# Two graph-attention layers: order of the start, stride-0 columns, places of the x loads, GpSimd row arguments

**Profiler page.** One profiled execution on the slowest core, in us unless ns is written; L12 is line 12 of the kernel. 1 busy time (PEld: TensorE's weight loads), 2 busy tenths in 40 slices (PEclk: granted clock), 3 DMA queues, 4 the chain that ended last, 5 costly groups with the idle time before them and its releaser, 6 DMA issues.

```text
span 520.8 us, 4951 instructions
## 1 busy us (share of the span) xinstructions
PE 494.4 (95%) x1437; PEld 239.6 (46%) x1437; DVE 429.4 (82%) x867; ACT 235.0 (45%) x418; POOL 127.7 (25%) x100
## 2 busy tenths in 40 slices
PE   5889999999999999999999989999999999999990
PEld 4434454544445445555444434444444444444440
DVE  4879787899868898698977999899979999799323
ACT  3777666667866777766761121023102200113133
POOL 0399990004101140012300143013101120031111
PEclk9789999999999999999999999999999999999996
DMA  8999798889979899888630000101010001001100
GB/s 308 385 386 380 253 318 317 258 282 300 336 255 299 284 309 308 279 285 272 215 115 7 21 0 21 41 1 40 20 60 1 20 21 40 2 0 40 40 20 21
DMA packets 43976, 85.42 MB, mean 164 GB/s; under 512 B 3049, under 2 KB 3374, under 8 KB 43950
## 3 DMA queue, kind: packets, MB, share of 16 engines
q1 hardware_dynamic: 39504, 76.56, 43.6%
q10 hardware_dynamic: 4446, 8.56, 4.5%
HBM read 80.87 MB, written 4.23 MB: 163 GB/s over the span
## 4 chain that ended last, share of the span: by engine, by line
PE 88%; DVE 6%; DMA 2%; ACT 1%; issue 1%; POOL 0%; ACTq 0%; POOLq 0%; DVEq 0%
PE acc L1034 79%; PE turned L962 5%; DVE weights L776 3%; DMA adj_in<-in_adj_dram 2%; PE misc L1065 1%; DVE mask_t L686 1%; ACT mask L484 1%; PE misc L1053 1%; DMA mask_t<-in_L_gnn_b_dram 1%; DVE rows L807 0%; DVE agg L842 0%; DVE rows L799 0%; PE acc L989 0%; DVE stats L816 0%; ACT adj_in L558 0%
## 5 line engine op out<-in xcount | busy, mean ns | idle before, releaser
L1034 PE MATMUL acc<-weights,values 128*128 128x512 f32 x736 | 332.3, 596 | 1.5 <-DVE weights L776 1.5
L776 DVE SCALAR_TENSOR_TENSOR weights<-r_rows,factor_t,mask_t 128x1024 f32<-128x1024 f32 x184 | 237.0, 1320 | 38.6 <-PE acc L1034 35.7
L1034 PEld LDWEIGHTS acc<-weights,values 128*128 128x128 f32 x736 | 134.3, 191 | 145.2 <-issue 135.8
L484 ACT ACTIVATE mask<-adj_in 128x1024 fp8e4<-128x1024 int32 x128 | 128.4, 1048 | 6.8 <-DMA adj_in<-in_adj_dram 6.8
L1034 PE MATMUL acc<-mask_t,values 128*128 128x512 f32 x272 | 119.0, 592 | 0.0
L776 DVE SCALAR_TENSOR_TENSOR mask_t<-r_rows,factor_t,mask_t 128x1024 f32<-128x1024 f32 x68 | 88.5, 1349 | 3.9 <-PE acc L1034 3.9
L429 POOL TENSOR_TENSOR rstd<-variance,half_neg 128x4 f32<-128x4 f32 x16 | 28.7, 1794 | 218.5 <-DVE variance L829 179.9
L1034 PEld LDWEIGHTS acc<-mask_t,values 128*128 128x128 f32 x272 | 51.4, 190 | 63.1 <-issue 59.1
L492 ACT ACTIVATE mask_t<-turned 128x512 f32<-128x512 f32 x64 | 38.1, 595 | 69.3 <-PE turned L962 66.6
L962 PEld LDWEIGHTS turned<-ident,mask 128*128 128x128 f32 x256 | 32.5, 143 | 36.9 <-issue 32.3
L558 ACT ACTIVATE adj_in<-adj_in,shift_n,rstd 128x128 f32<-128x128 f32 x32 | 13.2, 482 | 78.6 <-DVE shift_n L833 78.6
(11 more groups left out here) (135 smaller groups left out, 209.0 us busy)
## 6 DMA issues: line engine op xcount, KB each, us to landing
adj_in<-in_adj_dram SPq DMA_DIRECT2D x128, 512.0 KB, 4.4
mask_t<-in_L_gnn_inlayer_dram SPq DMA_DIRECT2D x8, 256.0 KB, 5.1
mask_t<-in_x_dram SPq DMA_DIRECT2D x4, 512.0 KB, 10.1
r_rows<-r_dram ACTq DMA_DIRECT2D x4, 512.0 KB, 5.8
rows<-in_x_dram ACTq DMA_DIRECT2D x8, 256.0 KB, 3.5
x_dram<-rows ACTq DMA_DIRECT2D x8, 256.0 KB, 3.6
adj_in<-x_dram SPq DMA_DIRECT2D x8, 256.0 KB, 2.7
out_dram<-adj_in ACTq DMA_DIRECT2D x8, 256.0 KB, 2.0
```

Source lines behind the costliest of these rows:

```text
L484: A.activation(mask[:, n % 2, h * 2 * BLOCK:(h + 1) * 2 * BLOCK], flat(adj_in[:, n % SLOTS, 2 * h:2 * h + 2, :]), ACT.Relu, scale=BIG, sat ...
L776: V.scalar_tensor_tensor(place_of(n), r_rows[:, seg % 2, :], factor_t[layer][:, jt:jt + 1], mask_bytes(g, q, k, 0, GROUP), ALU.max, ALU.mu ...
L1034: ins = mm(acc[seg % 2][b][:, :], values[:, jt, :], place_of(n)[:, b * BLOCK:(b + 1) * BLOCK], start=jt == 0, stop=jt == TILES - 1)
```

**Old kernel.**

- time, median of 3 runs: 522.97 us (521.89 to 523.05)
- the profiled execution: 522.56 us, span 520.8 us
- TensorE busy: 494.4 us (95%)
- VectorE busy: 429.4 us (82%)
- ScalarE busy: 235.0 us (45%)
- GpSimd busy: 127.7 us (25%)
- GpSimd, values of tiles 8 to 31 (L403): 24 operations, 39.1 us, mean 1642 ns
- DMA from 20 to 50 us: 385 to 387 GB/s
- chain that ended last: PE 88%, DVE 6%, DMA 2%

**Task.**

```python
# layer 0: attention scores from another feature matrix, values are x itself
h = inlayer2 @ W.T + b
f1 = h @ w1 + b1;  f2 = h @ w2 + b2
logits = f1[:, None] + f2[None, :]
coefs = softmax(leaky_relu(logits, 0.01) + (-1e9) * (1 - (adj > 0)))
x = layernorm(x + coefs @ x)
# layer 1: scores and values from the normed x
h = x @ W;  s1 = h @ a1;  s2 = h @ a2
e = leaky_relu(s1[:, None] + s2[None, :], 0.2)
h_prime = softmax(where(adj > 0, e, -1e12)) @ h
x = layernorm(x + elu(h_prime))
```

**Modification.** The two score vectors are loaded ahead of the matrix `w0`, and `b0` goes to a row and a column of its own. Columns that were copied to 128 x 128 tiles are read with stride 0 as the matmul's stationary operand. One score row (`u0_rows`, second half) is made first, and the other only at tile 4. The shift's matmuls move behind the extremes. The second half of the first row arguments goes through a ScalarE copy to GpSimd, and ScalarE's and TensorE's order of the first two masks changes. The x loads go behind chunks 0, 5, 9 and 13; they were behind chunks 1, 2, 4 and 6.

```diff
@@ sync
             load_chunk(0)
-            load_chunk(1)
             load_x(0)
-            load_chunk(2)
-            load_x(1)
-            for n in range(3, CHUNKS):
+            for n in range(1, CHUNKS):
                 load_chunk(n)
-                if n == 4:
-                    load_x(2)
-                if n == 6:
-                    load_x(3)
+                if n in (5, 9, 13):
+                    load_x((n - 1) // 4)
@@ gpsimd
+            pool.wait_ge(s1_rows_kept, 1)
+            pool.wait_ge(shift_made, 2)
+            second = r_rows[:, 0, BLOCK:2 * BLOCK]
+            G.tensor_scalar(second, second, bound_r[:, 0:1], spread[:, 0:1], ALU.add, ALU.min).then_inc(second_r_args_made, 1)
@@ scalar
+            for k, vec in enumerate((w0_1, w0_2)):
+                act.dma_start(vec_rows[k:k + 1, :], vec.rearrange("(o h) -> o h", o=1)).then_inc(vec_loaded, 16)
             act.dma_start(w0_sb, w0).then_inc(w0_loaded, 16)
-            for k, vec in enumerate((w0_1, w0_2, b0)):
-                act.dma_start(vec_rows[k:k + 1, :], vec.rearrange("(o h) -> o h", o=1)).then_inc(vec_loaded, 16)
+            act.dma_start(b0_row, b0.rearrange("(o h) -> o h", o=1)).then_inc(biases_loaded, 16)
...
             make_mask(0)
-            make_mask(1)
-            store_mask(0)
+            act.wait_ge(s1_rows_done, 2)
+            A.activation(r_rows[:, 0, BLOCK:2 * BLOCK], acc[1][1][:, :], ACT.Copy).then_inc(s1_rows_kept, 1)
...
+            store_mask(0)
+            act.wait_ge(first_r_args_made, 1)
+            half = r_rows[:, 0, 0:BLOCK]
+            A.activation(half, half, ACT.Exp, scale=k0).then_inc(r_first_ready, 1)
+            make_mask(1)
+            act.wait_ge(second_r_args_made, 1)
+            half = r_rows[:, 0, BLOCK:2 * BLOCK]
+            A.activation(half, half, ACT.Exp, scale=k0).then_inc(r_first_ready, 1)
             store_mask(1)
@@ vector
-            for k in range(2):
-                V.tensor_copy(w_wide[:, k * P:(k + 1) * P], w_cols[:, k:k + 1].to_broadcast([P, P])).then_inc(w_wide_made, 1)
-            V.tensor_copy(b_wide, w_cols[:, 2:3].to_broadcast([P, P])).then_inc(b_wide_made, 1)
-            dve.wait_ge(u_rows_done, 1)
-            V.tensor_copy(u0_rows, misc[0][:, 0:2 * P]).then_inc(u_rows_kept, 1)
+            def keep_u0(k):
+                dve.wait_ge(u_rows_done, 2 - k)
+                V.tensor_copy(u0_rows[:, k * P:(k + 1) * P], misc[k][:, 0:P]).then_inc(u_rows_kept, 1)
+            keep_u0(1)
...
-            for h in range(2):
-                dve.wait_ge(s1_rows_done, h + 1)
-                V.tensor_scalar(r_rows[:, 0, h * BLOCK:(h + 1) * BLOCK], acc[1][h][:, :], bound_r[:, 0:1], spread[:, 0:1],
-                                ALU.add, ALU.min).then_inc(first_r_args_made, 1)
+            dve.wait_ge(s1_rows_done, 1)
+            V.tensor_scalar(r_rows[:, 0, 0:BLOCK], acc[1][0][:, :], bound_r[:, 0:1], spread[:, 0:1],
+                            ALU.add, ALU.min).then_inc(first_r_args_made, 1)
@@ tensor
             pe.wait_ge(vec_kept, 1)
+            mm(misc[1][:, 0:P], w_cols[:, 1:2].to_broadcast([P, P]), w0_sb, start=True, stop=True).then_inc(u_rows_done, 1)
             mm(acc[1][0][:, 0:2], w0_sb, w_cols[:, 0:2], start=True, stop=True).then_inc(u_done, 1)
...
-            turn_mask(0)
             pe.wait_ge(ext_diag_made, 1)
             mm(misc[1][:, 400:402], ones[0:2, :], ext_diag[:, :], start=True, stop=True).then_inc(bound_done, 1)
-            mm(acc[1][1][:, :], u1_wide, feat_t[:, BLOCK:2 * BLOCK], start=True, stop=True).then_inc(s1_rows_done, 1)
-            turn_mask(1)
+            turn_mask(0)
@@ tensor, first tiles
             for jt in range(K):
                 first_products(jt, 0)
+                if jt == 2:
+                    turn_mask(1)
```

More of the change, by code:

```diff
@@ L105, in gat_resnorm_pair_kernel @@
         bound_n = [sb(f"bound_n{k}", [P, 1]) for k in range(2)]
-        w_cols = sb("w_cols", [P, 3])
+        w_cols = sb("w_cols", [P, 2])
+        b_col = sb("b_col", [P, 1])
         u_pair = sb("u_pair", [P, 2])
@@ L133, in small @@
             return early(2)[:, (12 + k) * P:(12 + k + n) * P]
-        w0_sb, w1_sb, w1_t, b_wide, u1_wide, ones, x_sum, product = [small(k) for k in range(8)]
+        w0_sb, w1_sb, w1_t, ones, x_sum, product = [small(k) for k in range(6)]
         u0_rows = small(9, 2)
-        w_wide = small(11, 2)
         a_wide = small(13, 2)
@@ L140, in gat_resnorm_pair_kernel @@
         x_parts = small(16, 4)
-        vec_rows = small(20)[0:3, :]
+        vec_rows = small(20)[0:2, :]
+        b0_row = small(26)[0:1, :]
         a_rows = small(21)[0:2, :]
@@ L183, in gat_resnorm_pair_kernel @@
         const_ready = sem("const_ready")
-        w_wide_made = sem("w_wide_made")
         u_done = sem("u_done")
@@ L196, in gat_resnorm_pair_kernel @@
         extremes_made = sem("extremes_made")
-        b_wide_made = sem("b_wide_made")
+        b0_turned = sem("b0_turned")
+        b_col_kept = sem("b_col_kept")
         ext_turned = sem("ext_turned")
@@ L200, in gat_resnorm_pair_kernel @@
         ext_diag_made = sem("ext_diag_made")
+        shift_done = sem("shift_done")
         shift_made = sem("shift_made")
@@ L206, in gat_resnorm_pair_kernel @@
         first_r_args_made = sem("first_r_args_made")
+        s1_rows_kept = sem("s1_rows_kept")
+        second_r_args_made = sem("second_r_args_made")
         r_first_ready = sem("r_first_ready")
@@ L469, in _ @@
             A.activation(u_pair[:, :], acc[1][0][:, 0:2], ACT.Copy).then_inc(u_kept, 1)
-            A.activation(u1_wide, acc[1][0][:, 0:1].to_broadcast([P, P]), ACT.Copy).then_inc(u_kept, 1)
             for n in range(len(BY_TENSOR)):
@@ L503, in _ @@
             A.activation(values[:, :, 0], factor_b[0][:, :], ACT.Copy).then_inc(factors_made, 1)
-            for h in range(2):
-                act.wait_ge(first_r_args_made, h + 1)
-                half = r_rows[:, 0, h * BLOCK:(h + 1) * BLOCK]
-                A.activation(half, half, ACT.Exp, scale=k0).then_inc(r_first_ready, 1)
+            store_mask(0)
[6 more added lines that the diff above has]
+            A.activation(half, half, ACT.Exp, scale=k0).then_inc(r_first_ready, 1)
             store_mask(1)
@@ L674, in _ @@
             dve.wait_ge(vec_turned, 1)
-            V.tensor_copy(w_cols[:, :], misc[0][:, 2 * P:2 * P + 3]).then_inc(vec_kept, 1)
-            dve.wait_ge(vec_kept, 1)
-            for k in range(2):
-                V.tensor_copy(w_wide[:, k * P:(k + 1) * P], w_cols[:, k:k + 1].to_broadcast([P, P])).then_inc(w_wide_made, 1)
-            V.tensor_copy(b_wide, w_cols[:, 2:3].to_broadcast([P, P])).then_inc(b_wide_made, 1)
-            dve.wait_ge(u_rows_done, 1)
-            V.tensor_copy(u0_rows, misc[0][:, 0:2 * P]).then_inc(u_rows_kept, 1)
+            V.tensor_copy(w_cols[:, :], misc[0][:, 2 * P:2 * P + 2]).then_inc(vec_kept, 1)
+            def keep_u0(k):
+                dve.wait_ge(u_rows_done, 2 - k)
+                V.tensor_copy(u0_rows[:, k * P:(k + 1) * P], misc[k][:, 0:P]).then_inc(u_rows_kept, 1)
+            keep_u0(1)
             dve.wait_ge(u_rows_kept, 1)
@@ L688, in _ @@
             ins.then_inc(score_kept, 1)
+            dve.wait_ge(b0_turned, 1)
+            V.tensor_copy(b_col[:, :], misc[0][:, P:P + 1]).then_inc(b_col_kept, 1)
             dve.wait_ge(score_done, 1)
@@ L698, in _ @@
             V.reduce_max(ext_row[:, :], misc[1][0:2, 256:256 + P], AX.X).then_inc(ext_row_made, 1)
-            V.reduce_sum(shift[:, :], misc[1][:, 404:406], AX.X).then_inc(shift_made, 1)
             dve.wait_ge(ext_row_made, 1)
@@ L702, in _ @@
             V.tensor_scalar(ext_diag[:, :], ident[0:2, 0:2], ext_row[:, 0:1], None, ALU.mult).then_inc(ext_diag_made, 1)
+            dve.wait_ge(shift_done, 1)
+            V.reduce_sum(shift[:, :], misc[0][:, 404:406], AX.X).then_inc(shift_made, 1)
             dve.wait_ge(bound_done, 1)
@@ L892, in _ @@
                     make_value(jt + 3)
+                if jt == 4:
+                    keep_u0(0)
+                    dve.wait_ge(u_rows_kept, 2)
                 if jt in (5, 7, 9, 11, 13, 15):
@@ L965, in _ @@
             pe.wait_ge(const_ready, CONSTS)
-            pe.wait_ge(vec_loaded, 16 * 3)
-            turn(misc[0][:, 2 * P:2 * P + 3], vec_rows, ident[0:3, 0:3]).then_inc(vec_turned, 1)
-            turn_features(0)
+            pe.wait_ge(vec_loaded, 16 * 2)
+            turn(misc[0][:, 2 * P:2 * P + 2], vec_rows, ident[0:2, 0:2]).then_inc(vec_turned, 1)
             pe.wait_ge(w0_loaded, 16)
             pe.wait_ge(vec_kept, 1)
+            mm(misc[1][:, 0:P], w_cols[:, 1:2].to_broadcast([P, P]), w0_sb, start=True, stop=True).then_inc(u_rows_done, 1)
@@ L971, in _ @@
             mm(acc[1][0][:, 0:2], w0_sb, w_cols[:, 0:2], start=True, stop=True).then_inc(u_done, 1)
-            pe.wait_ge(w_wide_made, 2)
-            mm(misc[0][:, 0:P], w_wide[:, 0:P], w0_sb, start=True, stop=True)
```

(19 more changed lines are left out.)

**Estimate beforehand.** The prediction took TensorE to bound the kernel from about 31 us, with a chain setting the start before. It summed 522.97 + 4 (late tile 28) + 0.5 (lower clock) and predicted 527.5 us, range 523.0 to 531.0.

**Effect.** Change in run time: +1.2%.

The changed kernel takes 528.6 us (median of 6 runs, 526.37 to 530.12) against 522.93 us before: a ratio of 1.0117, 95% interval 1.0093 to 1.0141. The profiled execution took 530.12 us (span 528.2 us), the slowest of the six, so its trace shows somewhat more loss (7.4 us of span) than the median.

What follows compares the result with a forecast made beforehand.

Steps and rivals of the forecast that it cites:

- The main cause: Second x load behind chunk 5: GpSimd's chain ends near 83.5 us, TensorE starts tile 28 about 4 us later than before.
- That nothing later gives the wait back: Stretch after tile 28: TensorE is busy throughout, so nothing gives back the 4 us later start.
- The term for a lower clock behind the idle time: After some 6 us of idle time: lower granted clock may cost about 1 us more; 0.5 entered the sum.
- TensorE reaches the steady tiles 1.5 to 2.5 us earlier: Kernel start: earlier scores, a shorter chain and sooner chunk 5 bring TensorE to steady tiles 1.5 to 2.5 us earlier.
- Scores did start sooner: Kernel start, VectorE: scores were forecast to begin some 2.5 us earlier.
- The second half's row matmul leaves the chain: Start chain on TensorE: 2.02 us for the second half's row matmul was to drop out.
- The landing of the second x load: Load feeding GpSimd's values: three more chunks of 2.7 us move it from 20.98 to about 29 us.
- GpSimd's chain: From second x load to end of power: may shrink from 57 to 53 to 56 us, ending near 83.5 us.
- the first alone, which the prediction expected to shrink: GpSimd's first operation: it alone was slowed by its neighbours, so the chain may shrink from 57 to 53 to 56 us.
- its way to the other side: GpSimd's sums run much faster while VectorE stands, tile 28 almost on time, about 521.3 us; faster by over 0.3%: 0.08.
- the forecast start of tile 28: TensorE at tile 28: start at about 85 us instead of 81.36, 4 us later than before.

**Why the prediction was right, and which terms were not.**

The prediction was a slowdown to 527.5 us, in a range of 523 to 531 us; the change measured 528.6 us against 522.93.

**The main cause was named rightly.** The change puts the second x load behind chunk 5 of the adjacency matrix instead of chunk 2. GpSimd makes 24 tiles of values from it and the two loads behind it, sums x and takes a power, in one chain, and VectorE waits for that power after tile 27, before it can make tile 28's weights. In the changed kernel's trace GpSimd starts at 36.13 instead of 20.98 us and ends at 86.05 instead of 78.24; TensorE stands 3.29 us for tile 28 and then runs eight matmuls in 5.27 us instead of 3.60. With only VectorE's two operations on the bound moved to the next segment, and every load as late as before, the kernel took 523.66 us: 5.0 of the 6.1 us were that wait and what followed it. With only the x loads put back it took 524.83 us, 3.8 us less than the change by the ratios.

**That nothing later gives the wait back held.** The difference is 7.95 us in the traces right behind the wait and 7.4 us at the end of the spans, with TensorE busy for nearly all of what lies between (404.5 of the 406 us from 94 to 500 us).

**The term for a lower clock behind the idle time was too small for this trace.** The prediction put 0.5 us into its sum; the eight matmuls behind the wait took 1.67 us longer, at a granted clock of 0.52.

**"TensorE reaches the steady tiles 1.5 to 2.5 us earlier" was wrong.** It reached them, the long run of whole tiles, 4.0 us later, at 35.91 instead of 31.91 us. Scores did start sooner (6.14 instead of 8.26 us), and the extremes were ready near 12.7 us. Then three things gave it back:

- "The second half's row matmul leaves the chain" failed: both halves now stand ahead of the extremes' transpose on TensorE, and took 3.71 us there. VectorE waited 3.25 us behind them, and the bound was ready at 17.3 us, against 16.2 before. In the trace with the x loads put back and TensorE's transposes of the second mask moved up, with the same instructions up to there, these four matmuls took 1.98 us, so a part of this is their rate.
- TensorE's transposes of the second mask (mask 1) went behind three tiles' products on the first half of the rows. Those three products took 5.46 us, so ScalarE stood 4.82 us for the transposes, masks 2 and 3 waited on it, and the DMA queue, whose slots free up only when masks are made, ran dry (0 GB/s from 26 to 28 us).
- Those products ran at the lower rate, six matmuls in 5.46 us at a granted clock of 0.50. With filler work for TensorE in the idle gap before them, and the x loads put back, they took 3.09 us and the kernel 521.21 us. With mask 1's transposes moved up instead, and the x loads put back, it took 521.54 us. With the x loads put back alone it took 524.83 us, so either edit takes off what the new start costs; in the filler's trace the steady tiles still began at 33.91 us.

**The landing of the second x load, forecast at about 29 us, was the same error once more.** It was worked out from chunks of 1 MB (the kernel has 64 of them, not 32) at full DMA rate; because the queue ran dry the load landed at 35.97 us. With the x loads moved alone, in the kernel before, GpSimd did begin at 29.32 us. It then stood 3.86 us for the third load, a wait that the prediction leaves out, and that kernel took 524.5 us, 0.43% more than before.

**GpSimd's chain was over-sized.** Forecast 53 to 56 us, measured 49.9 us from first value to power, 7.3 us less than before. The values took 36.1 instead of 39.1 us; the first alone, which the prediction expected to shrink, had taken 4.88 us before. The sums and the power took 13.9 instead of 18.2 us, because GpSimd runs faster when VectorE stands still: the same 128 x 512 addition took 2.14 us beside VectorE's weights and 1.28 us while VectorE waited, and with VectorE's wait moved away six of them took 13.39 us in all instead of 10.59. The prediction had this only as its way to the other side. The Trainium skill's "GPSIMD Engine Reference", section "1. Specifications", says that GpSimd's SBUF interfaces are shared with VectorE and contended when VectorE has two SBUF inputs; the trace agrees, as those weights read two SBUF tiles. The late landing (7 us) and the shorter chain (3 to 6 us) cancelled most of each other, which is why the forecast start of tile 28, 85 us, was off by only 2.6 us. To that extent it is luck that the time came so close to 527.5 us: with the x loads moved alone, where the load did land near 29 us, the loss was only about 2 us.

**How the late start and the late load add up is only in part shown.** The x loads moved alone cost 0.43%, the new start alone 0.44%, both together 1.17%; the sum of the two lies within the noise of that. In a single trace the two do not simply add: tile 28 starts when GpSimd's power is ready, so TensorE's own delay vanishes in the wait. But with the new start the second x load also lands at 35.97 us instead of some 29, and GpSimd ends at 86.05 us instead of the 82.44 of the x loads moved alone. With mask 1's transposes moved up and the x loads left late, the fastest run took 524.51 us, with GpSimd at work from 31.89 us, and the median was 528.15 us, no better than the change; what set the slower runs is open.

**What to carry to other kernels.**

Before a load is moved back, follow its whole consumer chain, also on an engine that is far from busy, to the next point where a busy engine waits for it: here GpSimd, busy for a quarter of the span, was enough to cost 1%. Where an engine in the middle must wait for a side chain whose result is needed only later, put that wait as late as the result allows; two small operations moved gave 5 us. And in a start that passes through all engines, work moved ahead on one engine delays what stands behind it there, and buffer slots freed late show up again as loads that land late.

**What was not expected of the hardware.**

**TensorE's rate at the start differs between executions of the same instructions.** Across the kernels with the change's start, whose instructions are the same up to there but for the order of the loads, the four 128 x 512 row matmuls near 10 us took 1.98 us in one trace and 3.78 us in five others. The Trainium skill's "TensorE: Matmul & The Clock Gate", section "What's actually happening", says that how many matmuls run at the lower clock varies between runs of one kernel; the traces agree. The times spread by 6.1 us with the change's start and the x loads put back, and by 1.9 us with filler work before the first products; that the rate makes this spread is not shown, since one execution of each was traced.

**The same idle time lowered the rate once and not another time.** Behind the wait of 3.29 us for tile 28 the eight matmuls took 5.27 us in the changed kernel. With mask 1's transposes moved up, they took 3.67 us behind a wait of 3.30 us.

**The granted clock in the profile does not show all of it.** Busy time of TensorE in the changed kernel, by stretch (window, length, PE, PEclk, DMA share, GB/s):

```profile
8.00:16.00 8.00, 8.00 (x28) 1.00 1.05 391
20.00:26.00 6.00, 6.00 (x10) 0.50 0.67 232
```

The column reads 1.00 (2.4 GHz) from 8 to 16 us, yet the four row matmuls in it took 0.93 us each, as the products did from 20 us on at 0.50 (1.2 GHz), 5.46 us for six; in the steady tiles one takes 0.43 us. The same page of the Trainium skill, section "Seeing it yourself", warns that the recorded events of the clock gate can't be fully trusted. Here, early in the execution, the matmuls' own durations are the better evidence.
